# Attention with split operands: where the low part of a context is computed, and three tiles for the normalised contexts

### Which function is being tuned?

```python
xn = _layernorm(x)                                   # x: (8, 512, 512) float32
q, k, v = split(xn @ Wqkv_w.T + Wqkv_b)              # 16 heads of 32
attn = softmax(einsum('bthd,bshd->bhts', q, k) / sqrt(32))
s = einsum('bhts,bshd->bthd', attn, v).reshape(b, 512, 512) @ out_w.T + out_b
g = silu(moe(xn))                                    # router, 32 experts, a shared expert
return x + s * g
```

### What was edited?

The tile `norm` exists three times in place of twice, in space that lay unused between other tiles: the contexts of j = 0 and j = 2 have one each, those of j = 1 and j = 3 share one. ScalarE's first write of a group waits for the low part of two groups before only where j is odd; for j = 2 of the first batch it waits for the experts' rows instead, since the new tile lies where the experts' tiles were. VectorE's low parts move: from slot 4 to slot 5 for j = 0 and j = 3; at j = 2 the one of the group before stays in slot 5, and the one of j = 0 goes from slot 4 to slot 7. Elsewhere only the index of the tile changes.

```diff
+    norm = [norm[0], norm[1], norm2, norm[1]]
...
-        def head_out(unit, g, g2, h):
+        def head_out(unit, g, c, h):
...
-            if h == 0 and (not isinstance(g, int) or g > 1):
-                act.wait_ge(clo_done, g - 1)
-            act.activation(norm[g2][h * HD:(h + 1) * HD, :], pv[h % 2][rows(h, 2), :], ACT.Ln
+            if h == 0 and (not isinstance(g, int) or g > 2):
+                act.wait_ge(clo_done, g - 1 if c % 2 else g - 2)
+            if h == 0 and isinstance(g, int) and g == 2:
+                rows_added(act)
+            act.activation(norm[c][h * HD:(h + 1) * HD, :], pv[h % 2][rows(h, 2), :], ACT.Ln
...
-                    normalise(g - 1, (j + 1) % 2)
-                if s == 4 and j == 2:
+                    normalise(g - 1, (j - 1) % G)
+                if s == 5 and j != 1 and not first:
+                    ctx_low_part(g - 1, (j - 1) % G)
+                if s == 7 and j == 2:
                     ctx_low_part(g - 2, 0)
-                if s == (5 if j == 2 else 4) and j != 1 and not first:
-                    ctx_low_part(g - 1, (j - 1) % G)
                 if pair == 0 or opens(s, j):
                     high_probs(unit, pair)
...
-            sb(both, "low_rest", [P, (38656 - 36864) // 4])
+            norm2 = sb(both, "norm2", [P, S])
```

More of the change, by code:

```diff
@@ L984, in sem @@
         return keep.enter_context(nc.semaphore(name))
-    v_cols1, xin1, probs, p_hi, p_lo = low
+    v_cols1, xin1, probs, p_hi, p_lo, norm2 = low
     qk_hi = [sb(f"{a}_hi", [P, S], F32R) for a in "qk"]
@@ L1304, in head_out, with invert @@
             act.activation(ctx_low[:], pv[h % 2][rows(h, 1), :], ACT.Copy).then_inc(low_copied, 1)
-        def invert(g, g2):
+        def invert(g, c):
             act.wait_ge(log_done, GH * (g + 1))
-            act.activation(norm[g2][:], norm[g2][:], ACT.Exp, scale=-1.0).then_inc(inv_done, 1)
+            act.activation(norm[c][:], norm[c][:], ACT.Exp, scale=-1.0).then_inc(inv_done, 1)
         def ctx_high(g, c):
             act.wait_ge(nrm_done, g + 1)
-            act.activation(ctx_hi[:, c, :], norm[c % 2][:], ACT.Identity, bias=v_bias[:, c:c + 1]
+            act.activation(ctx_hi[:, c, :], norm[c][:], ACT.Identity, bias=v_bias[:, c:c + 1]
                            ).then_inc(chi_done, 1)
@@ L1362, in step @@
                 if pair == 0 and (h >= 2 or not first):
-                    head_out(unit - 2, g if h >= 2 else g - 1, (j if h >= 2 else j + 1) % 2, (h - 2) % GH)
+                    head_out(unit - 2, g if h >= 2 else g - 1, (j if h >= 2 else j - 1) % G, (h - 2) % GH)
                 if s == 0 and j == 0 and not first:
@@ L1366, in step @@
                 if s == 2 and not first:
-                    invert(g - 1, (j + 1) % 2)
+                    invert(g - 1, (j - 1) % G)
                 if pair == 1 and not opens(s, j):
@@ L1379, in scalar @@
         over_groups(act, step)
-        head_out(UNITS - 2, G * B - 1, 1, 2)
-        head_out(UNITS - 1, G * B - 1, 1, 3)
-        invert(G * B - 1, 1)
+        head_out(UNITS - 2, G * B - 1, G - 1, 2)
+        head_out(UNITS - 1, G * B - 1, G - 1, 3)
+        invert(G * B - 1, G - 1)
         ctx_high(G * B - 1, G - 1)
@@ L1398, in head_out, with normalise @@
                               ).then_inc(ctx_added, 1)
-        def normalise(g, g2):
+        def normalise(g, c):
             dve.wait_ge(inv_done, g + 1)
             dve.wait_ge(ctx_added, GH * (g + 1))
-            dve.tensor_tensor(norm[g2][:], norm[g2][:], ctx_sum[:], ALU.mult).then_inc(nrm_done, 1)
+            dve.tensor_tensor(norm[c][:], norm[c][:], ctx_sum[:], ALU.mult).then_inc(nrm_done, 1)
         def ctx_low_part(g, c):
             dve.wait_ge(chi_done, g + 1)
-            dve.scalar_tensor_tensor(ctx_lo[:, c, :], norm[c % 2][:], v_bias[:, c:c + 1],
+            dve.scalar_tensor_tensor(ctx_lo[:, c, :], norm[c][:], v_bias[:, c:c + 1],
                                      ctx_hi[:, c, :].bitcast(F32), ALU.add, ALU.subtract).then_inc(clo_done, 1)
@@ L1491, in vector @@
         head_out(UNITS - 1, G * B - 1, 3)
-        normalise(G * B - 1, 1)
+        normalise(G * B - 1, G - 1)
         ctx_low_part(G * B - 1, G - 1)
@@ L1721, in recurrent_moe_attention_kernel @@
                 attention_run, ahead = attention_stage(
-                    nc, keep, mem, ident, (v_cols1, xin1, probs, p_hi, p_lo),
+                    nc, keep, mem, ident, (v_cols1, xin1, probs, p_hi, p_lo, norm2),
                     w_hi, w_lo, xT_hi, xT_lo, qk_bias, v_bias, o_bias, xT, x, acc_rows, out, next_ready,
```

### Where does the old version spend its time?

How to read it: one execution, slowest core, us unless ns; L and a number is a source line. 1 busy time by engine, 2 the same in 40 slices (tenths; PEclk the granted TensorE clock), 3 DMA queues, 4 the chain that set the end, 5 groups by cost and what they waited for, 6 DMA issues and landing times.

```text
span 1523.8 us, 23337 instructions
## 1 busy us (share of the span) xinstructions
PE 1442.3 (95%) x7524; PEld 1158.6 (76%) x7524; DVE 1028.6 (68%) x1674; ACT 936.2 (61%) x1281; POOL 977.1 (64%) x590
## 2 busy tenths in 40 slices
PE   3999999998999999899999999999999999999986
PEld 2777777777888888766777777777778778778764
DVE  6776666532343222588788788888788887887784
ACT  3433333323555444377867877878778778778775
POOL 1444444444665764477688688687787687787775
PEclk9999999998999999999999999999999999999998
DMA  8244444627999996436446356346337347256243
GB/s 285 106 164 166 166 165 165 263 74 243 341 328 319 272 280 157 81 58 165 80 115 154 67 140 148 67 119 149 73 111 169 59 122 161 49 147 136 59 149 83
DMA packets 106365, 234.60 MB, mean 154 GB/s; under 512 B 19632, under 2 KB 20656, under 8 KB 101952
## 3 DMA queue, kind: packets, MB, share of 16 engines
q1 hardware_dynamic: 87344, 203.29, 45.2%
q0 software_dynamic: 18960, 30.52, 10.1%
HBM read 120.98 MB, written 61.97 MB: 120 GB/s over the span
## 4 chain that ended last, share of the span: by engine, by line
PE 78%; DVE 9%; issue 5%; ACT 3%; DMA 2%; POOL 1%; SPq 0%; DVEq 0%; POOLq 0%; ACTq 0%
PE pv L1567 11%; PE gu L617 11%; PE aux L1161 9%; PE gup L906 9%; PE mx L1545 6%; PE sc L1556 6%; PE yp L921 6%; PE aux L1171 6%; PE tp L647 5%; PE aux L1580 4%; DVE neg_max L1428 3%; PE tpe L894 2%; DVE p_hi L1391 2%; ACT probs L1288 2%; PE lgT L577 1%
## 5 line engine op out<-in xcount | busy, mean ns | idle before, releaser
L1505 POOL TENSOR_TENSOR p_lo<-probs,p_hi 128x1024 fp32r<-128x1024 f32 x256 | 619.6, 2421 | 215.0 <-DVE p_hi L1391 137.1
L1288 ACT ACTIVATE probs<-sc 128x1024 f32<-128x1024 f32 x256 | 262.1, 1024 | 112.9 <-PE sc L1556 107.9
L1428 DVE TENSOR_REDUCE neg_max<-mx 128x2 f32<-128x1024 f32 x256 | 311.3, 1216 | 11.1 <-PE mx L1545 9.2
L1567 PE MATMUL pv<-p_hi,v_cols 128*96 128x512 f32 x512 | 204.0, 398 | 4.4 <-POOL p_lo L1505 4.2
L1567 PE MATMUL pv<-p_lo,v_cols 128*96 128x512 f32 x512 | 202.6, 396 | 0.0
L1391 DVE CAST p_hi<-probs 128x1024 fp32r<-128x1024 f32 x144 | 131.3, 911 | 92.0 <-ACT probs L1288 85.1
L1545 PE MATMUL mx<-k_stack,q_stack 96*128 96x512 f32 x512 | 165.7, 405 | 16.4 <-DVE neg_max L1428 15.6
L1556 PE MATMUL sc<-q_stack,k_stack 98*128 98x512 f32 x512 | 166.4, 406 | 8.1 <-ACT probs L1288 6.2
L275 POOL DMA_INDIRECT slot_table<-entry,slot_no x128 | 127.8, 999 | 43.7 <-issue 43.7
L788 POOL DMA_INDIRECT acc_rows<-ys,tokens x64 | 94.8, 1482 | 89.4 <-ACT ys L852 65.1
L906 PEld LDWEIGHTS gup<-xt,raw_gu 128*128 128x128 f32 x1024 | 144.5, 198 | 5.6 <-issue 2.2
(11 more groups left out here) (196 smaller groups left out, 3072.7 us busy)
## 6 DMA issues: line engine op xcount, KB each, us to landing
raw_gu<-in_W_gate_dram SPq DMA_DIRECT2D x32, 512.0 KB, 5.3
raw_gu<-in_W_up_dram SPq DMA_DIRECT2D x32, 512.0 KB, 8.2
raw_dn<-in_W_down_dram SPq DMA_DIRECT2D x32, 512.0 KB, 9.0
q_stack<-q_hi SPq DMA_DIRECT2D x128, 128.0 KB, 3.2
k_stack<-k_hi SPq DMA_DIRECT2D x128, 128.0 KB, 3.2
xT_hi<-xT SPq DMA_DIRECT2D x9, 1024.0 KB, 4.9
xT_lo<-xT SPq DMA_DIRECT2D x9, 1024.0 KB, 8.8
xin<-in_x_dram SPq DMA_DIRECT2D x8, 1024.0 KB, 8.3
```

What stands on the lines that cost most here:

```text
L1288: act.activation(probs[pair][:], sc[:], ACT.Exp, scale=SCALE).then_inc(exp_done, 1)
L1428: dve.tensor_reduce(neg_max[h // 2][:, h % 2, 2 * tp:2 * tp + 2], mx[:], AX.X, ALU.max, negate=True).then_inc(mx_read, 1)
L1505: pool.tensor_tensor(p_lo[pair][:], probs[pair][:], p_hi[pair][:].bitcast(F32), ALU.subtract).then_inc(plo_done, 1)
L1567: last = pe.matmul(pv[h % 2][0:VW, :], v_cols[c // 2][:, 2 * pair + n, (c % 2) * 2 + h // 2, first:first + 3, :] .rearrange("p b d -> p (b ...
```

### How long did it take before?

| what | value |
| --- | --- |
| median of 3 runs | 1527.07 us (1525.63 to 1527.33) |
| the profiled execution: time, span | 1525.51 us, 1523.8 us |
| TensorE busy | 1442.3 us, 95% |
| VectorE, ScalarE, GpSimd busy | 1028.6, 936.2, 977.1 us (68%, 61%, 64%) |
| shares of the chain that ended last | TensorE 78%, VectorE 9%, issue 5%, ScalarE 3% |

### What was expected?

The prediction took TensorE to bound attention, with a detour through VectorE at j = 2: 7 times 1.25 us, 8.8 us, less a tenth or two, other moves nothing, giving 1519 us, range 1513 to 1525 in 8 of 10 cases.

### Faster or slower?

The edit hardly moved the run time (-0.37%).

The changed kernel takes 1519.72 us (median of 7 runs, 1518.99 to 1523.04), the kernel before 1525.63 us (7 runs, 1524.84 to 1527.33). The ratio is 0.9963, with a 95% interval of 0.9952 to 0.9975: 5.9 us, 0.37%, faster. The profiled execution has a span of 1517.3 us, before 1523.8.

A forecast was written before the change was run, and what follows sets the result against it.

The forecast's parts named there:

- one term too large: Third group (j = 2), slots 1 to 5: TensorE's loss of 1.25 us, 7 times, 8.8 us in all.
- The place: Group j = 2, slots 1 to 5: 14.52 us against 13.27 for four later slots; the chain leaves TensorE for VectorE.
- The size: Group j = 2: gain of 7 times 1.25 us, 8.8 us, less a tenth or two kept by slots 5 and 7.
- What the low part costs: VectorE's slot 4 at j = 2: ctx_lo costs 1795 ns, the reduction behind it 1216 ns; the change removes ctx_lo there.
- ScalarE's wait for the low part: ScalarE at slot 4, once per batch after the first: 7 waits, 11.2 us, removed by the third tile, not on the path.
- Groups j = 0 and j = 3: Low part moved from slot 4 to 5: the same load shifted by one slot, counted as nothing.
- The last batch: End of attention: can lose about 1 us, since its last products wait for the low part of its third group.
- The rival: j = 0, slot 5: ctx_lo before the cast could delay values products 1795 ns in 7 batches, 12.6 us; slower by over 0.2%: 0.07.

### Why was the prediction right, and one term too large?

The main cause of the measured 5.9 us is VectorE's slot 4 in the third group (j = 2) of each batch; a batch has four groups of eight slots. There the low part `ctx_lo` stood in front of the cast to p_hi and the row maxima while GpSimd was in the middle of p_lo, its subtraction of 128x1024. The low part took 1.76 us in place of 0.73, and GpSimd's next operation, the sum of gate and x, then went ahead of the cast, which took 1.79 us in place of 0.68. That made the reduction late, and TensorE stood 1.01 us for it. With the low part gone from there the group takes 27.05 us in place of 28.04; in batches 2 to 7 no other group changes by more than 0.03. With this one move and the third tile of `norm`, and the other two low parts back in their old slots, the kernel took 1519.71 us, as much as with the whole change (1519.72).

- The place. The prediction put the loss at j = 2, between slots 1 and 5, with 1.25 us per batch, from two stretches of four slots in the chain. That was right: these four slots fell from 14.52 to 13.27 us, by slot 5 alone.
- The size: some 8 us were predicted, 5.9 measured. The term that was too large is seven times 1.25 us, of which the prediction let the fuller slots 5 and 7 keep a tenth or two. In batches 2 to 7 the group gained 0.99 us each: the low part of the group before, which stays in slot 5, now meets p_lo and takes 1.76 us in place of 0.73, and slot 6 grows by 0.26. A run that kept only 8 of the 512 columns of the other low part in slot 4 shows the same link: where the low part in slot 5 took 1.76 or 1.77 us, slot 6 took 3.67, and where it took 0.73, 3.32. Six batches gain 0.99 us, the last 0.71, the first loses 0.19; that is 6.44 us in the profiled executions, by the unrounded times. That the predicted time, 1519 us, is only 0.7 us off is in part luck: it was counted from 1527.07 us, the median of three runs of the kernel before, and seven runs gave 1525.63.
- What the low part costs. The prediction took its 1795 ns as VectorE's work in front of the cast. It is not: the low part takes 0.73 to 0.75 us where GpSimd is just done, and the rest is waiting. With only 8 of the 512 columns left at the old place, that piece still took 1.22 to 1.24 us. And the larger part of the harm came one instruction later: with the low part left where it was and GpSimd's sum of gate and x set one slot later, the cast took 0.68 us in place of 1.79 and slot 5 got back some 1.1 of its 1.25 us.
- ScalarE's wait for the low part, 11.2 us in 7, was predicted not to lie on the path. Right: with the third tile alone, the wait gone and the low parts at their old places, the kernel took 1525.8 us against 1525.5.
- Groups j = 0 and j = 3 were counted as nothing, as the same load one slot later. The time is nothing, as said, but the reason is another. In their old places the low parts took some 2.39 and 2.56 us, in slot 5 they take 0.74 and 0.73 (batches 2 to 7), since p_lo is nearly over when VectorE comes to them. That is most of the 23.2 us by which VectorE's busy time fell: with these two put back to slot 4 VectorE was busy 1025.9 us, for 1005.4. It is worth no time, since that kernel was as fast; at j = 3 in slot 4 the cast behind the low part took 0.68 us, as no other operation of GpSimd was ready.
- The last batch, it was said, could lose about 1 us. From its first slot to its last it gained 0.85: 103.54 to 102.69 us. Behind that, some 0.46 us went again, by a cast and not by a wait of the last products: in slot 5 of the last group the low part of the third took 2.40 us and the cast behind it 2.04, and the last value products ended 6.95 us after the last slot began, for 6.49 before and 6.50 with this low part in slot 4.
- The rival, a cast held up at j = 0 by the low part in slot 5 for 12.6 us in all, did not come. The slots of j = 0 are the same within 0.02 us in the fourth batch, and the low part there takes 0.74 us, not 1.8.

That the wait is for the whole of GpSimd's instruction is what the Trainium skill states on the page "SBUF — State Buffer", section "SBUF: two separate sides", also for a VectorE instruction with two SBUF inputs; the eight columns, which took 1.22 to 1.24 us and ended 0.02 to 0.03 us after p_lo, agree. The same page of the Trainium skill, section "Who interferes with whom", states that a reduction never contends on this chip; here all 256 reductions of the changed kernel took 1203 to 1228 ns, also beside GpSimd's operations. They read `mx` in PSUM, so no run here shows it for a reduction of SBUF.

What stays open: what decides whose turn it is when p_lo ends and both engines have an instruction there. With the piece of 8 columns the cast went first in four of six batches and the sum in two, in one execution. That kernel's median is 3.0 us under the kernel before; no run here shows whether its other executions have more batches in which the sum goes first.

### What carries over to other kernels?

When an instruction of VectorE with both inputs in SBUF shows a mean well above its least duration, lay its rows beside GpSimd's: if it ends at a fixed distance behind GpSimd's, its length is a wait, and a place where GpSimd is just done can be worth more than a place with less work around it. Count as well what GpSimd can start when the wait ends, since this may take the turn of VectorE's next instruction; most of the loss that TensorE saw here came only with that second wait. And ask of each such wait whether the bottleneck feels it: 23 us of VectorE's time were saved here, and the two moves that saved most of them brought nothing.

### What did the runs show of the hardware?

- VectorE's waits for GpSimd stand in the profile as busy time of the waiting instruction, not as idle time before it. The same 1674 instructions are 1028.6 us in one order and 1005.4 in the other, and an instruction of 8 columns is recorded with 1.24 us.
- Which of two waiting instructions comes first is not read off their recorded starts. With starts at 1028.08 for both, the cast took 0.68 us and GpSimd's sum 1.83; with the cast at 1137.13 and the sum at 1137.15, the cast took 1.86 and the sum 1.29.
